# Rotary products of q's second half: added on VectorE in place of TensorE's accumulation

### What is the reference?

```
def attn_layer(x, Wqkv, qs, ksc, Wo):
    q, k, v = jnp.split(x @ Wqkv, 3, -1)          # 16 heads of 64
    ...
    q = l2norm(q) * qs
    k = l2norm(k) * ksc
    ...
    q = q * cos * scale + rotate_half(q) * sin * scale
    k = k * cos * inv + rotate_half(k) * sin * inv
    out = local_attention(q, k, v)                # window 32, each token sees 64 keys
    return out.transpose(0, 2, 1, 3).reshape(b, n, INNER) @ Wo

x = attn_layer(shift_tokens(x), ...) + x          # six times
x = ffn_layer(shift_tokens(x), ...) + x
```

### Which lines change?

For the second half of q's heads (h = 1), VectorE first writes the swapped product to SBUF, then multiplies the PSUM bank by the cosine table in place, then adds both into the first of the two arrays in SBUF. TensorE turns only that array for this half. The first half stays as it was. Two semaphores order VectorE's own instructions.

```diff
         def rotate(eng, dst, src, g, n):
 
+            m = src.shape[1] // DH
+            eng.tensor_tensor(heads(dst[:, 0, :]), heads(src),
+                              tab[:, layer(g) % 2, n, g % NT, :].unsqueeze(1).to_broadcast([P, m, DH]), ALU.mult)
+            return swap_product(eng, dst, src, g, n)
+
+        def swap_product(eng, dst, src, g, n):
+
             b, t = layer(g) % 2, g % NT
             m = src.shape[1] // DH
             v4 = dst[:, 1, :].rearrange("p (h a d) -> p h a d", a=2, d=DH // 2)
             s4 = src.rearrange("p (h a d) -> p h a d", a=2, d=DH // 2)
-            eng.tensor_tensor(heads(dst[:, 0, :]), heads(src),
-                              tab[:, b, n, t, :].unsqueeze(1).to_broadcast([P, m, DH]), ALU.mult)
             for a in range(2):
...
                 def rotate_q(g, h):
                     wait_tile(dve, (q_done[0], q_squared[1])[h], g)
                     wait_tile(dve, tq_done[h], g - 1)
-                    rotate(nc.vector, rot_q[:, :, h * HALF:(h + 1) * HALF], bank[h][:], g, 0).then_inc(q_rotated[h], 1)
+                    both = rot_q[:, :, h * HALF:(h + 1) * HALF]
+                    if h == 0:
+                        rotate(nc.vector, both, bank[h][:], g, 0).then_inc(q_rotated[0], 1)
+                        return
+                    swap_product(nc.vector, both, bank[h][:], g, 0).then_inc(q_swapped, 1)
+                    wait_tile(dve, q_swapped, g)
+                    own = tab[:, layer(g) % 2, 0, g % NT, :].unsqueeze(1).to_broadcast([P, HEADS // 2, DH])
+                    nc.vector.tensor_tensor(heads(bank[h][:]), heads(bank[h][:]), own, ALU.mult).then_inc(q_scaled, 1)
+                    wait_tile(dve, q_scaled, g)
+                    nc.vector.tensor_tensor(both[:, 0, :], bank[h][:], both[:, 1, :], ALU.add).then_inc(q_rotated[1], 1)
...
                 def turn_q(g, h):
                     wait_tile(pe, q_rotated[h], g)
                     wait_last(pe, ((o_ready[0], to_read[1])[h], g - 2), (tk_read[h], g - 1))
-                    turn(h, [[rot_q[:, a, cols(i)] for a in range(2)] for i in pairs_of(h)], tq_done[h])
+                    turn(h, [[rot_q[:, a, cols(i)] for a in range(2 - h)] for i in pairs_of(h)], tq_done[h])
```

More of the change, by code:

```diff
@@ L580, in build @@
         q_rotated = [sem(f"q_rotated{h}") for h in range(2)]
+        q_swapped = sem("q_swapped")
+        q_scaled = sem("q_scaled")
         ss_ready = [sem(f"ss_ready_{n}") for n in "qk"]
```

### What did one profiled run look like?

One profiled execution on the slowest core, in us unless ns is written; L12 is line 12 of the kernel. 1 busy time (PEld: TensorE's weight loads), 2 busy tenths in 40 slices (PEclk: granted clock), 3 DMA queues, 4 the chain that ended last, 5 costly groups with the idle time before them and its releaser, 6 DMA issues.

```text
span 645.9 us, 26123 instructions; the slowest of 8 cores (641.0 to 645.9 us)
## 1 busy us (share of the span) xinstructions
PE 573.2 (89%) x10721; PEld 462.6 (72%) x10721; DVE 522.0 (81%) x1104; ACT 510.7 (79%) x1121; POOL 467.4 (72%) x303
## 2 busy tenths in 40 slices
PE   3246678999999999999999999999999999999773
PEld 1035446777888888888878888888888788887663
DVE  6986556988888988899888889888998888889533
ACT  2513378788999989999889999989998899998710
POOL 2042778888888887788887888877888887787101
PEclk9758688999999999999999999999999999999976
DMA  7310433222423423333524234233335221222200
GB/s 179 111 32 2 109 91 100 68 71 61 110 75 93 120 62 99 88 89 101 140 67 105 74 82 132 62 79 104 96 97 140 69 62 44 55 61 55 73 8 14
DMA packets 42020, 52.96 MB, mean 82 GB/s; under 512 B 11312, under 2 KB 23472, under 8 KB 41904
## 3 DMA queue, kind: packets, MB, share of 16 engines
q1 hardware_dynamic: 40656, 50.64, 29.3%
q10 hardware_dynamic: 1248, 0.66, 0.6%
HBM read 19.30 MB, written 0.33 MB: 30 GB/s over the span
## 4 chain that ended last, share of the span: by engine, by line
PE 73%; POOL 8%; DVE 4%; issue 3%; ACT 2%; DMA 1%; POOLq 0%; DVEq 0%; ACTq 0%
PE bank L1034 19%; PE bank L1091 18%; PE bank L1139 9%; PE bank L1151 8%; PE sim L1128 7%; PE bank L1069 6%; PE bank L1167 3%; POOL rn L728 2%; POOL rot_k L671 2%; POOL rot_k L667 1%; PE bank L1146 1%; POOL rot_k L738 1%; PE sim L1116 1%; PE bank L1176 1%; PE bank L1175 1%
## 5 line engine op out<-in xcount | busy, mean ns | idle before, releaser
L728 POOL TENSOR_TENSOR rn<-ss,neghalf 128x16 f32<-128x16 f32 x60 | 174.2, 2904 | 35.5 <-DVE ss L875 34.0
L832 ACT ACTIVATE prob<-sim,off,qsc 128x64 f32<-128x64 f32 x480 | 145.6, 442 | 1.1 <-DVE off L899 0.7
L667 POOL TENSOR_TENSOR rot_k<-k_tok,tab 128x1024 f32<-128x1024 f32 x30 | 71.3, 2377 | 47.0 <-DVE k_tok L885 47.0
L873 DVE TENSOR_REDUCE ss<-sq 128x16 f32<-128x1024 f32 x60 | 73.2, 1219 | 32.9 <-ACT sq L796 28.0
L1091 PE MATMUL bank<-w_hi,xs_hi 128*128 128x512 f32 x180 | 87.2, 484 | 8.0 <-ACT sq L788 3.6
L671 POOL TENSOR_TENSOR rot_k<-k_tok,tab 128x512 f32<-128x512 f32 x60 | 75.4, 1278 | 0.0
L1091 PE MATMUL bank<-w_hi,xs_lo 128*128 128x512 f32 x180 | 74.1, 412 | 0.0
L1091 PE MATMUL bank<-w_lo,xs_hi 128*128 128x512 f32 x180 | 73.4, 408 | 0.0
L738 POOL TENSOR_TENSOR rot_k<-rot_k 128x1024 f32<-128x1024 f32 x30 | 70.9, 2363 | 2.3
L1034 PE MATMUL bank<-turn_sb,rot_q 128*128 128x128 f32 x480 | 63.4, 276 | 0.8 <-DVE oT L920 0.8
L1139 PE MATMUL bank<-wo_sb,oT 128*128 128x128 f32 x480 | 62.4, 283 | 1.3 <-issue 1.3
(11 more groups left out here) (154 smaller groups left out, 1312.3 us busy)
## 6 DMA issues: line engine op xcount, KB each, us to landing
v_win<-v_tok SPq DMA_DIRECT2D x180, 128.0 KB, 2.6
w_whole<-wqkv SPq DMA_DIRECT2D x18, 512.0 KB, 4.5
v_win<-v_tok SPq DMA_DIRECT2D x108, 64.0 KB, 2.0
wo_sb<-wo SPq DMA_DIRECT2D x6, 512.0 KB, 4.7
w_sb<-w SPq DMA_DIRECT2D x6, 384.0 KB, 4.9
w_sb<-w2b SPq DMA_DIRECT2D x6, 192.0 KB, 4.7
x<-x SPq DMA_DIRECT2D x30, 31.8 KB
qk_sb<-qk_rows SPq DMA_DIRECT2D x6, 128.0 KB, 4.4
```

The costliest lines, as they stand in the source:

```text
L667: eng.tensor_tensor(heads(dst[:, 0, :]), heads(src), tab[:, b, n, t, :].unsqueeze(1).to_broadcast([P, m, DH]), ALU.mult)
L728: nc.gpsimd.tensor_tensor(rn[:, w, :], ss[:, w, :], neghalf[:], ALU.pow).then_inc(rn_ready[w], 1)
L832: i = nc.scalar.activation(prob[:, h, :], sim[:, h % 2, (h // 2) * KEYS:(h // 2 + 1) * KEYS], ACT.Exp, bias=off[:, h:h + 1], scale=qsc[:, ...
L873: nc.vector.tensor_reduce(ss[:, w, :], heads(sq[:]), AX, ALU.add).then_inc(ss_ready[w], 1)
```

### How fast was the old version?

| | |
|---|---|
| median of 3 runs | 648.66 us (645.4 to 651.99) |
| the profiled execution | 647.7 us, span of its slowest core 645.9 us |
| spans of the 8 cores | 641.0 to 645.9 us, granted clock 0.943 to 0.953 |
| busy share of the span | PE 89%, PEld 72%, DVE 81%, ACT 79%, POOL 72% |
| busy from 193 to 545 us (352 us) | PE 350.6, DVE 307.3, ACT 328.1, POOL 299.0 |
| chain that ended last | PE 73%, POOL 8%, DVE 4%, issue 3%, ACT 2% |

### What happened to the run time?

Run time went up by 0.64%.

The changed kernel takes 652.04 us in the median (650.05 to 654.59) against 647.91 us for the kernel before (645.4 to 651.99), 20 runs each. The ratio is 1.0064, 95% interval 1.005 to 1.0078: 4.1 us slower.

A forecast was written before the change was run, and what follows sets the result against it. TensorE was taken as nearly full, with an equally long loop through VectorE, TensorE, ScalarE and GpSimd. About 2 us from 0 to 0.15 us a step, plus half a microsecond filling and draining, gave 651 us, range 643 to 660.

The forecast's parts named there:

- VectorE's added time: VectorE's rotation of q's second half, right before the gated values: 2.10 us, with hand-overs about 2.2, so 0.85 us more a step.
- The slack in front of the FFN's second product: Gated values end at 342.20, TensorE's second FFN product starts at 342.93: 0.73 us of slack, so it comes 0.12 us late.
- The lateness behind that slack: Second FFN product and the turns behind it come 0.12 us late; VectorE's idle 0.38 us before the input split absorbs it.
- The later steps: No VectorE idle before the split; clamp of 0.72 us read as waiting on GpSimd: some 0.55 of 0.85 us hidden, 0.3 not.
- What all this added up to: Net cost a step in the body after the hidden parts: 0 to 0.15 us, about 2 us in all.
- Filling and draining: Start and end of the pipeline, outside the steady steps: half a microsecond more.
- TensorE's saving can't pull the split forward: VectorE is now what is late: At VectorE's split of the input: TensorE's four dropped products, 0.52 us a step, cannot make it earlier.
- The way to the other side: TensorE's fullness sets the step, VectorE's 0.77 us wait takes the longer rotation: 8 us saved, 641 us; faster by over 1%: 0.19.

### Why was the prediction right?

Main cause of the measured outcome: VectorE's rotation of the second half became 0.86 us longer a step (1.26 to 2.12 us) in front of the gated values, where only 0.58 us of slack lay, and TensorE's saved 0.43 us a step could hardly be used, because its next turns, those of the probabilities, wait for ScalarE to read the first turned half. VectorE's part alone, with the four products put back on TensorE, gave a ratio of 1.0131 (1.0107 to 1.0155); TensorE's part alone, the kernel before with just those four products left out, gave 0.9974 (0.9947 to 1.0001); together they give 1.0064 (1.005 to 1.0078). In the body, the 25 steps from VectorE's fifth split of the input to its thirtieth, the two parts add up: VectorE's cost is 7.5 us with the four products in place and 7.4 us without them, TensorE's saving 1.1 to 1.2 us. The ratios of the whole kernel add up less well (1.0131 times 0.9974 is 1.0105); that gap is about as large as their intervals allow.

The time was right: 651 us were forecast, 652.04 were measured. That it came so near is in part luck, as the body's cost was put too low and the rest of the kernel too high.

- VectorE's added time, forecast at 0.85 us a step: 0.86 measured. In-place product and sum cost about the 0.68 us of a 512-wide product, 0.70 and 0.69 us.
- The slack in front of the FFN's second product, put at 0.73 us: it was 0.58 us, measured as the time from the gated values to the copy of the turned values, 2.74 us before and 2.16 after. The 0.73 held only up to the start of the product, not along the row of TensorE's work behind it. With the sum left out, VectorE's rotation was 0.13 us longer than before, and nothing was lost; the 0.73 us of the sum then cost 0.30 us a step, and a second sum, 0.73 us more, cost 0.71.
- The lateness behind that slack, said to be taken up by VectorE's 0.38 us of idle time before the split of the input: this step failed. VectorE waits for TensorE there, so the split comes late with TensorE, and 0.34 us of idle time remain. The lateness, 0.28 us instead of the 0.12 forecast, comes back as a longer step: 17.97 us instead of 17.68.
- The later steps, where the clamp, a small VectorE instruction ahead of the split, was drawn out to 0.72 us and GpSimd's chain was said to hide some 0.55: right for the steps that this chain held. The clamp takes 0.17 us there now, and steps of 17.89 us became 17.95. But the same layer also had steps of 17.68 and 17.35 us, which rose to 17.97; the forecast had nothing for them.
- What all this added up to, 0 to 0.15 us a step and about 2 us: too small. The body grew by 0.25 us a step, 6.3 us over 25 steps.
- Filling and draining, half a microsecond more: wrong in sign. The time ahead of the body rose by 0.2 us, but the time after the last input split fell from 67.58 to 66.11 us, and with the four products put back it was 67.43. So the saving on TensorE seems to count there, though the cores of one kernel differ by about as much. Which instruction of the last steps is released earlier stays open.
- "TensorE's saving can't pull the split forward: VectorE is now what is late". The saving is indeed nearly lost, but this step failed in its reason. VectorE waits for TensorE before the split in every step of the body (0.34 us in nearly all). TensorE is held by ScalarE: the turns of the probabilities begin 1.95 us after the first turn of q with 16 products and with 12. When the first half's turns were cut from 8 products to 4 too, this fell to 1.52 us and the body from 449.62 to 444.54 us with VectorE's work unchanged.
- The way to the other side, half of 0.52 us a step or 8 us: with the saving alone, free of VectorE's cost, some 2 us came through (645.14 against 647.35 us), which is hardly clear of the noise.

### What carries over to other kernels?

An engine that is 99% busy (TensorE, 350.6 of 352 us) is not by that the place where time is won: ask what its next instruction behind the removed ones waits for. Here it waits for another engine to read a bank, and what helped was to shorten the work in front of that reader. On the paying side, follow the slack from the delayed result to the next instruction that the other engine really waits for, over all the work in between, and expect what goes beyond it to count nearly in full (here 0.71 us a step of each further 0.73).

### What did the runs show of the hardware?

VectorE and GpSimd can block each other in SBUF. With the sum taken of two arrays in SBUF the kernel took 678.16 us. That sum of 512 columns took 1.70 us beside a GpSimd product, and with one input in PSUM 0.69 us beside the same product; and GpSimd's two products behind it took 2.94 us instead of 2.52. The Trainium skill (SBUF — State Buffer, "Who interferes with whom") states this: an instruction of VectorE with two SBUF inputs contends with a GpSimd instruction that reads SBUF, and one with at most one SBUF input does not, as long as it is outside VectorE's modes that use two ports. The sums agree on both. The clamp of 16 columns, with one SBUF input, was held all the same in the kernel before: it ran from 418.01 to 418.73, until GpSimd's sum of k ended, and takes 0.17 us elsewhere. No run here shows whether it was in such a mode.

A wait between two VectorE instructions had a price of its own. The swapped product of 0.74 us was followed after 0.66 us by an independent instruction (411.85 to 412.51 in the kernel before), and after 0.78 us by the in-place product that waits for it (340.99 to 341.77 in the changed kernel); the in-place product of 0.70 us was followed after 0.73 us by the sum. So about 0.12 us for each hand-over, 0.24 of the 0.86 us. The Trainium skill (VectorE: DVE Perf Modes, "The DRAIN you can't avoid") reports a chain of copies in which the semaphores cost nothing extra; in this kernel's traces a wait does cost time, and the measurement decides.
